# Small-head attention in units of four heads and 128 queries, value matmuls of two key chunks together, first loads inside the phase

**Trace summary.** One profiled execution on the slowest core, in us unless ns is written; L12 is line 12 of the kernel. 1 busy time (PEld: TensorE's weight loads), 2 busy tenths in 40 slices (PEclk: granted clock), 3 DMA queues, 4 the chain that ended last, 5 costly groups with the idle time before them and its releaser, 6 DMA issues. The chain is left out here.

```text
span 639.3 us, 8932 instructions; the slowest of 8 cores (635.1 to 639.3 us)
## 1 busy us (share of the span) xinstructions
PE 491.1 (77%) x3130; PEld 227.7 (36%) x3130; DVE 356.7 (56%) x771; ACT 326.6 (51%) x527; POOL 282.7 (44%) x208
## 2 busy tenths in 40 slices
PE   0399999873734899999999943285867999998486
PEld 0153333231621344444544422122533533322254
DVE  2688888103854665556565027423647988860174
ACT  1487777841333244444443513322646977779353
POOL 1067685301610057777877830020331776670024
PEclk9999999985556799999999965557885999999689
DMA  7300210004000100000000000001001011110000
GB/s 169 90 2 11 57 54 33 8 0 103 1 0 0 35 1 1 1 1 0 1 2 2 2 10 0 1 1 58 14 5 51 0 55 38 51 39 19 2 0 10
DMA packets 10318, 14.77 MB, mean 23 GB/s; under 512 B 3533, under 2 KB 4946, under 8 KB 10146
## 3 DMA queue, kind: packets, MB, share of 16 engines
q1 hardware_dynamic: 10274, 14.20, 8.7%
HBM read 14.07 MB, written 0.13 MB: 22 GB/s over the span
## 5 line engine op out<-in xcount | busy, mean ns | idle before, releaser
L553 DVE TENSOR_REDUCE a_mx<-a_ps_m 128x1 f32<-128x400 f32 (+1 forms) x256 | 140.1, 573 | 27.8 <-PE a_ps_m L398 24.9
L474 ACT ACTIVATE a_prob<-a_ps_s 128x1024 f32<-128x1024 f32 (+1 forms) x104 | 105.3, 1022 | 34.7 <-PE a_ps_s L372 32.4
L1134 DVE TENSOR_REDUCE a_mx<-a_ps_m 128x1 f32<-128x400 f32 (+1 forms) x128 | 70.8, 572 | 40.2 <-PE a_ps_m L1019 39.1
L398 PE MATMUL a_ps_m<-a_k,a_q_max 128*128 128x400 f16 (+1 forms) x256 | 85.3, 348 | 10.0 <-issue 4.9
L1082 ACT ACTIVATE a_prob<-a_ps_s 128x1024 f32<-128x1024 f32 (+1 forms) x56 | 53.9, 963 | 63.2 <-PE a_ps_s L996 62.5
L1184 POOL TENSOR_TENSOR a_sum_w<-a_sum_w,a_prob 128x1024 f32<-128x1024 f32 x32 | 75.2, 2350 | 13.8 <-ACT a_prob L1082 12.5
L384 PE MATMUL a_ps_o<-a_prob,a_v 128*32 128x256 f32 (+1 forms) x832 | 66.0, 391 | 1.8 <-ACT a_acc L519 1.6
L372 PE MATMUL a_ps_s<-a_q_exp,a_k 128*128 128x512 f16 (+1 forms) x208 | 62.2, 381 | 1.4 <-POOL a_q_exp L342 1.4
L1008 PE MATMUL a_ps_o<-a_prob,ctx_v 128*64 128x256 f32 (+1 forms) x416 | 57.3, 393 | 0.0
L242 POOL TENSOR_SCALAR a_raw_w<-a_raw_w 128x512 f32<-128x512 f32 (+1 forms) x24 | 36.7, 1528 | 35.0 <-ACT f_w L234 35.0
L398 PEld LDWEIGHTS a_ps_m<-a_k,a_q_max 128*128 128x128 f16 x256 | 25.1, 98 | 71.7 <-DVE a_mx L553 39.0
(11 more groups left out here) (376 smaller groups left out, 844.5 us busy)
## 6 DMA issues: line engine op xcount, KB each, us to landing
a_raw_w<-in_f_wg SPq DMA_DIRECT2D x7, 256.0 KB, 3.8
a_raw_w<-in_f_wu SPq DMA_DIRECT2D x7, 256.0 KB, 2.9
a_raw_w<-in_f_wd SPq DMA_DIRECT2D x7, 256.0 KB, 2.8
a0n_stage<-in_ctxT SPq DMA_DIRECT2D x2, 400.2 KB, 7.4
weights<-in_a_wq SPq DMA_DIRECT2D x2, 256.0 KB
weights<-in_a_wk_a SPq DMA_DIRECT2D x2, 256.0 KB
weights<-in_a_wv_a SPq DMA_DIRECT2D x2, 256.0 KB
weights<-in_f_we SPq DMA_DIRECT2D x1, 512.0 KB
```

Source lines behind the costliest of these rows:

```text
L398: nc.tensor.matmul(ps_m[op["count"]["mm"] % 2 ^ 1][:, 0:n], q_max[:, op["par"], op["j"], q * P:(q + 1) * P], k16[:, op["g"], k0:k0 + n], s ...
L474: nc.scalar.activation(prob[0:n, (op["count"]["qk"] - 1) % 4, :], ps_s[op["count"]["qk"] % 2 ^ 1][0:n, :], ACT.Exp).then_inc(ex, 1)
L553: nc.vector.reduce_max(mx[:, op["q"], op["j"], op["piece"]:op["piece"] + 1], ps_m[op["count"]["mm"] % 2 ^ 1][:, 0:n], AX.X).then_inc(mr, 1)
L1134: nc.vector.reduce_max(mx[:, op["q"], op["j"], op["piece"]:op["piece"] + 1], ps_m[(op["count"]["mm"] - 1) % MB][:, 0:n], AX.X).then_inc(mr, 1)
```

**Starting point.**

| | before |
|---|---|
| time, median of 3 runs | 641.2 us |
| the profiled execution: time; span of its slowest core | 641.08 us; 639.3 us |
| busy, slowest core: TensorE, VectorE, ScalarE, GpSimd | 77%, 56%, 51%, 44% of the span |
| maxima on VectorE (L553), both phases | 256, 140.1 us busy, 573 ns each |
| exponentials on ScalarE (L474), both phases | 104, 105.3 us busy, 1022 ns each |
| value matmuls on TensorE (L384), both phases | 832 records, 66.0 us busy, 391 ns each |

**Reference program.**

```python
qh = (q @ Wq + bq).reshape(B, LQ, 16, 8).transpose(0, 2, 1, 3)
kh = (k @ Wk + bk).reshape(B, LKV, 16, 8).transpose(0, 2, 1, 3)   # k = v = ctx_512, LKV = 1601
vh = (v @ Wv + bv).reshape(B, LKV, 16, 8).transpose(0, 2, 1, 3)
attn = softmax(einsum('bhqd,bhkd->bhqk', qh, kh) * 8 ** -0.5)
out = einsum('bhqk,bhkd->bhqd', attn, vh).transpose(0, 2, 1, 3).reshape(B, LQ, 128)
x = x + out @ Wo + bo          # _L0_xattn; the last one (_L3_xattn) has no biases
```

**Change tried.** A unit is now a group of four heads with 128 of the 256 queries, so there are eight, each with 16 M matmuls, seven steps (two key chunks each, the last with one) of S, an exponential of 128 x 1024, and the value products of two chunks in a row. A value product is 9 columns wide and streams 128 queries instead of 256. One query tile serves M and S; the negated maxima are copied into its rows by four one-row activations. V is projected for all heads at once with 144 columns, three chunks to a bank; a key piece leaves PSUM in one ScalarE pass, and GpSimd makes its second part from that. The layer norm and the first loads move into the phase's own block; the context is asked for in halves by ScalarE's queue at the start. In the last phase the first keys are projected ahead of the layer norm. The output of the first 128 queries is finished during the last unit. The diff, cut:

```diff
...
-def small_attention(nc, g, name, w, ahead, scale, has_bo, experts, context=False):
+def small_attention(nc, g, name, w, ahead, scale, experts, first=None):
...
+    G, HV, MROW = H // HG, DH + 1, 0
+    N = HG * P
+    SB, MB, PB, KB = 2, 2, 4, 6
+    CHUNKS = [list(range(2 * c, min(2 * c + 2, KT))) for c in range(-(-KT // 2))]
+    NCH = len(CHUNKS)
+    TRIPLES = [list(range(3 * c, min(3 * c + 3, KT))) for c in range(-(-KT // 3))]
+    HALVES = [(0, 801), (801, 800)]
...
-        layer_norm(nc, g, name + "n", ahead, context)
...
+        values = [dict(kind="V", triple=k) for k in range(len(TRIPLES))]
+        keys = [dict(kind="K", g=n, piece=k) for n in range(1, G) for k in range(NP_)]
...
+        for u in range(G * QT):
+            base = KT * u
+            window = base + head
...
+            pieces = [(j, k) for k in range(NP_) for j in range(HG)]
+            for i, (j, k) in enumerate(pieces):
+                timed.append((window + i * KT / len(pieces), dict(kind="M", j=j, piece=k, first=i == 0, **f)))
+            for k in range(NCH):
+                timed += [(base + 2 * k - 2, dict(kind="S", chunk=k, queries=q2, **f)), (base + 2 * min(k | 1, NCH - 1) + 0.5 + 0.01 * (k % 2), dict(kind="PV", chunk=k, **f))]
...
+            if first:
+                sp.dma_start(g.x[:, :, :], first["x"]).then_inc(x_in, 16)
+                sp.dma_start(g.cols[:, :], first["cols"]).then_inc(c_in, 16)
+                w.load_each(sp, "wk_a", "wk_b")
...
+            if first:
+                turn()
+            else:
+                for op in early[:NP_]:
+                    project_keys(op)
+                turn()
...
+                    if op["chunk"] == 0:
+
+                        pe.wait_ge(mf, at(op["queries"], "mf"))
+                        if op["u"] == 0:
+
+                            pe.wait_ge(k_zero, NP_)
+                            pe.wait_ge(pf, len(early) - NP_)
+
+                    pe.wait_ge(ex, at(op, "ex", SB))
+                    slot = ps_s[(op["count"]["qk"] - 1) % SB]
+                    for i, t in enumerate(CHUNKS[op["chunk"]]):
+                        n = rows(t)
+                        r = nc.tensor.matmul(slot[0:n, i * N:(i + 1) * N], k16[:, op["g"], t * P:t * P + n],
+                                             q16[:, op["g"], :, op["q"] * P:(op["q"] + 1) * P], start=True, stop=True)
...
-                    for j in range(HG):
-                        r = nc.tensor.matmul(ps_o[W * j:W * j + W, 0:S], v[0:n, op["g"], t, W * j:W * j + W],
-                                             prob[0:n, m % 4, j * S:(j + 1) * S], start=t == 0, stop=t == KT - 1)
+                    pe.wait_ge(ex, at(op, "pv", PB - SB))
+                    for i, t in enumerate(CHUNKS[op["chunk"]]):
+                        n = rows(t)
+                        for j in range(HG):
+                            h0 = (op["g"] * HG + j) * HV
+                            r = nc.tensor.matmul(ps_o[W * j:W * j + HV, 0:P], v[0:n, t, h0:h0 + HV],
+                                                 prob[0:n, m % PB, i * N + j * P:i * N + (j + 1) * P], start=t == 0, stop=t == KT - 1)
                     r.then_inc(pv, 1)
...
+            if first:
+                for h, (c0, n) in enumerate(HALVES):
+                    for part in range(2):
+                        act.dma_start(stage[part * DC:(part + 1) * DC, c0:c0 + n], first["ctxT"][:, c0:c0 + n]).then_inc(ctx_in[h], 16)
...
+                    nc.scalar.activation(kf[:, op["index"] % KB, 0:n], early_bank(op)[:, 0:n], ACT.Copy).then_inc(pf, 1)
...
+                    for j in range(HG):
+                        r0 = W * j + MROW
+                        r = nc.scalar.activation(q16[r0:r0 + 1, op["g"], j, op["q"] * P:(op["q"] + 1) * P], ps_w[r0:r0 + 1, 0:P], ACT.Copy)
+                    r.then_inc(mf, 1)
...
+                    nc.gpsimd.tensor_scalar(kneg[:, 0:n], kf[:, b, 0:n], g.cols[:, 2:3], None, ALU.mult).then_inc(kn, 1)
...
```

More of the change, by code:

```diff
@@ L90, in __init__ @@
     def __init__(self, nc, stack, name, sources, views, room):
-        self.tile, self.loads, start = {}, [], 0
+        self.tile, self.loads, self.each, start = {}, [], {}, 0
+        self.nc, self.stack, self.name, self.sources = nc, stack, name, sources
         self.arrived = stack.enter_context(nc.semaphore(f"{name}_weights"))
@@ L103, in tiles, with load_each @@
         return [self.tile[n] for n in names]
+    def load_each(self, sp, *names):
+        for n in names:
+            self.each[n] = self.stack.enter_context(self.nc.semaphore(f"{self.name}_{n}_here"))
+            sp.dma_start(self.tile[n], self.sources[n]).then_inc(self.each[n], 16)
     def load(self, sp):
@@ L107, in load, with layer_norm @@
             sp.dma_start(dst, src).then_inc(self.arrived, 16)
[L110 to L139, removed]
+def layer_norm(nc, g, name, ahead):
     with ExitStack() as c:
@@ L281, in small_attention @@
         split = ExpertSplit(nc, g, c, sem, name, experts)
-        layer_norm(nc, g, name + "n", ahead, context)
-        ps_s, ps_m = [pb(f"ps_s{i}", [P, 1024]) for i in range(2)], [pb(f"ps_m{i}", [P, 512]) for i in range(2)]
+        stage = sb("stage", [P, LK]) if first else None
+        ps_s, ps_m = [pb(f"ps_s{i}", [P, 2 * N]) for i in range(SB)], [pb(f"ps_m{i}", [P, 512]) for i in range(MB)]
         ps_o, ps_w = pb("ps_o", [P, 512]), pb("ps_w", [P, 512])
-        qk, ex, pv, mm, mr, nm = sem("scores"), sem("exped"), sem("pv"), sem("maxmm"), sem("maxed"), sem("negmax")
@@ L286, in small_attention @@
[L286 to L316, removed]
+        early_bank = lambda op: ps_s[op["bank"] // 2][:, op["bank"] % 2 * 512:op["bank"] % 2 * 512 + 512]
+        stats_done, moments_done, std_done = sem("stats_done"), sem("moments_done"), sem("std_done")
@@ new lines, in small_attention, with weights_here @@
+        mj, mf, ac, rc = sem("side"), sem("side_free"), sem("acc_out"), sem("recip")
+        if first:
+            x_in, c_in, id_in, v_in = sem("x_in"), sem("c_in"), sem("ident_in"), sem("ctx_v_in")
+            ctx_in, ctx_cast, ctx_split = [sem(f"ctx_in{h}") for h in range(2)], sem("ctx_cast"), sem("ctx_split")
+            made, ones_row = sem("made"), sem("ones_row")
+        def weights_here(engine, *names):
+            if first:
+                for n in names:
+                    engine.wait_ge(w.each[n], 16)
+            else:
+                engine.wait_ge(w.arrived, w.all)
@@ L319, in small_attention @@
-            timed.append((-KT - LEAD + 0.3 + i * 0.52, op))
+            op.update(bank=i % 4, place=i)
+            timed.append((head - 1 + 0.1 * i if i < 4 else head + 0.7 + (i - 4) * 0.72, op))
             if op["kind"] == "K":
[L321 to L329, removed]
@@ L344, in small_attention, with height @@
+        plan = Plan(timed, incs, dict(qk=0, ex=SB, pv=PB, mm=0, mr=MB, nm=0, mj=0, mf=1, ac=0, rc=0, pj=0, pf=0))
+        sides = {(op["kind"], op["u"]): op for op in plan.steps if op["kind"] == "Q2"}
+        def height(op):
+            return rows(CHUNKS[op["chunk"]][0])
         block = c.enter_context(nc.Block())
@@ L347, in _, with project_keys, turn @@
         def _(sp):
+            if first:
+                sp.dma_start(g.x[:, :, :], first["x"]).then_inc(x_in, 16)
+                sp.dma_start(g.cols[:, :], first["cols"]).then_inc(c_in, 16)
+                w.load_each(sp, "wk_a", "wk_b")
+                sp.dma_start(g.ident[:, :], first["ident"]).then_inc(id_in, 16)
+                w.load_each(sp, "wq", "bq", "wv_a", "wv_b", "wo", "bo")
+                sp.dma_start(g.ctx_v[:, :, :], first["ctxV"]).then_inc(v_in, 16)
+            ahead.load(sp)
             split.load(sp)
+            if first:
+                sp.wait_ge(v_in, 16)
         @block.tensor
         def _(pe):
-            pe.sem_inc(pv, 4)
-            pe.sem_inc(pf, 4)
-            pe.wait_ge(w.arrived, w.all)
-            pe.wait_ge(wsplit, 1)
+            pe.sem_inc(pv, PB)
+            def project_keys(op):
+                if first:
+                    pe.wait_ge(ctx_split, op["piece"] // 2 + 1)
+                    pe.wait_ge(ones_row, 1)
+                pe.wait_ge(wsplit, 1)
+                k0, n = PIECES[op["piece"]]
+                nc.tensor.matmul(early_bank(op)[:, 0:n], wk_a[:, op["g"], :], ctx_a[:, k0:k0 + n], start=True, stop=False)
+                nc.tensor.matmul(early_bank(op)[:, 0:n], wk_b[:, op["g"], :], ctx_b[:, k0:k0 + n], start=False, stop=True).then_inc(pj, 1)
+            def turn():
+                for t in range(NT):
+                    pe.wait_ge(xn_done, t + 1)
+                    if first and t == 0:
+                        pe.wait_ge(id_in, 16)
+                    nc.tensor.transpose(ps_o[:, t * P:(t + 1) * P], xn[:, t, :], g.ident[:, :]).then_inc(turned, 1)
+            if first:
+                turn()
+            else:
+                for op in early[:NP_]:
+                    project_keys(op)
+                turn()
             def emit(op):
```

(205 more changed lines are left out.)

231 lines of the change are left out of this document (79 added, 152 removed).

**Predicted.** Poor overlap before the exponentials, then TensorE's pace, then a serial tail were taken to bound the first and last phase. Changes of -19 and -9 us gave about 28 less, 613; predicted 612 us, between 590 and 631.

**Effect.** The kernel now needs 1.4% more time.

The change makes the kernel slower: 650.3 us (median of four runs) against 641.2, a ratio of 1.0135 with a 95% interval of 1.0104 to 1.0166. The forecast was 612.

The account below looks back on a forecast made before the run.

Parts of the forecast that it names:

- The start: Up to the first maxima matmul: context asked for at once and no barriers save 15 us in first phase, 5 in last.
- The fill: First maxima matmul to first exponential: half the maxima ahead, about half the ScalarE projection passes; 25 us become 14, 11 less per phase.
- The steady part: Maxima, scores and exponentials keep their sizes; value matmuls in twice the rounds lose 9 us in each phase.
- fixed cost of 0.07 us per round of four: Value matmuls: each round of four costs about 0.07 us extra; twice the rounds add 0.14 us per exponential, 7 to 8 per phase.
- The tail: Serial end of each phase: half the queries' output is done earlier, saving 2 us in each phase.
- The way to a slower end that was named: Sixteen halved value matmuls take 1.7 us, not 0.6, per exponential: some 115 us, ending near 715; slower by over 2%: 0.05.

**Why the prediction was wrong.**

The forecast was 612 us, faster; the change measured 650.3 us, 1.35% slower than 641.2. **Main cause: two waits between engines that each take their program in order, which the sum had no term for.** The larger is that GpSimd now splits every key piece in two passes, 1.3 and 0.9 us, 2.5 us from one piece to the next. With six staging buffers, ScalarE waits for a freed one. The first scores need two things from ScalarE that hang on this wait: the rows of the first unit's negated maxima, which were on their way through TensorE at 30.12 us and were copied at 36.88, and the PSUM banks that key pieces and scores share, the last of which was free at 36.98. The scores lost 11.7 us so over both phases. With twelve buffers and nothing else changed the kernel took 635.5 us, 14.8 less. The second is VectorE's four query writes in a row, 2 us without a maximum, while TensorE's program holds scores behind maxima matmuls that have no free bank. With the same writes one at a time between maxima, and the query projection two steps earlier, the kernel took 641.5 us, 8.8 less. Both waits also cost TensorE its clock: between the first exponential and the last copy of the two phases its cores ran at the half level, 1.2 GHz, for 11 to 18 us, against none before the change, 7 to 10 with twelve buffers, 4 to 8 with spread writes and none with both. With both edits the kernel took 627.9 us, below the 641.2 before the change. Either wait alone is about as large as the loss of 9.1 us, or larger. Of the 38 us between forecast and result the two make 22; the rest is in the points below, above all in the start.

The Trainium skill, "PSUM — Partial Sum Buffer", section "Engine vs sequencer instructions", says that the queues of ScalarE, VectorE and GpSimd are strictly first in, first out. The trace agrees: ScalarE's 1.09 us of one-row copies, ready to follow 30.12, ran behind the key copy of 36.47.

Point by point:

- **The start (up to the first maxima matmul), forecast 15 us less in the first phase and 5 in the last.** 11.5 less in the first; 0.6 more in the last, where the forecast was wrong. There the normed tokens are written by 479.94 us, but their transposes stand behind eight key matmuls in TensorE's program and run at 484.76, and the query tile then takes VectorE 1.97 us. This is read from the trace only; no run moved them.
- **The fill (from there to the first exponential), forecast 11 us less in each phase, because half the maxima stand ahead of the first exponential.** The size came out once the waits were gone: with twelve buffers and spread writes the fill is 13.5 and 15.1 us, where 14 were forecast from 25. The forecast gave no working for the 14, so this bears out the direction more than the sum. In the changed kernel the fill is 20.3 and 20.9, since halving ScalarE's passes put the other pass on GpSimd, whose time was not costed.
- **The steady part (the units, from the first exponential to the last value sum), forecast 9 us more in each phase, nearly all from value matmuls in twice the rounds.** The size and the reason were wrong: 18.3 and 16.3 us more, and the value matmuls became cheaper, 60.4 us busy against 66.0. The fixed cost of 0.07 us per round of four was misread. It was taken from 24 records in 1.82 us, but that stretch has a wait inside it: the last eight started at 592.76 us, after the last exponential had ended at 592.71. Measured, eight records before the change take 0.57 us, 16 halved ones 0.56 and 32 of these 1.00: the fixed cost belongs to the batch, about 0.12 us, and not to the round.
- **What else the steady part pays.** The maxima taken out of the fill come back. Before, the last group ran 13.4 us (122.0 to 135.4) without any maximum on VectorE. After, the last two units have the same work, but the earlier of them carries the last unit's 16 maxima, and they take 19.2 us (118.1 to 137.3). That is 5.8 us that the sum did not have (6.0 in the last phase): the fill's gain was counted whole, and about half of its 11 us only moved to the other end. With both waits gone the units still take about 12 us more than before (91.9 against 79.9 in the first phase): some 6 here, some 6 in the six units ahead, whose cause is open.
- **The tail (from there to the next norm), forecast 2 us less each.** 4.0 and 2.6 less.
- **The way to a slower end that was named, value matmuls no longer four abreast or with their weight loads in the open.** It did not happen: 32 records of 273 ns each ran in 1.00 us. The kernel became slower by a way that was not named.

**What to carry to other kernels.**

When work moves to a slower engine, multiply its time per piece by the pieces and look who waits for its buffers: an engine that runs in program order also holds back everything that stands behind that wait and every bank that its waiting inputs lie in, here the rows and the banks that the first scores needed. Work that must not stop a pacing engine is planned in pieces between its other work; here such a stop cost its own 2 us and, in 22 of 48 cases, TensorE's clock after it. And a smaller first unit shortens the fill but leaves the total as it was: the maxima that leave the front run under the last but one unit.

**What was not expected of the hardware.**

- On GpSimd the pass with one tensor and a column, 128 x 400 fp32 to fp16 (L701), took 1.28 us, longer than the sum of two tensors of that size (L704), 0.89 to 0.95 us.
- A ScalarE copy of one row of 128 took 0.27 us (L554, four in 1.09), as much as the copy of a 128 x 128 value sum (L561, 0.27 us): a row costs what a tile costs.
- After the stop, in which TensorE had no matmul from 31.6 to 38.0 us, the granted clock averaged 0.65 and 0.84 in the windows from 30 and from 40 us, between its full level of 2.4 GHz and the half, and a pair of scores took 1.04 us (38.02) in place of 0.59 to 0.60; without the stop the clock stayed at 1.00 there on the slowest core. A wait on another engine thus cost more than its own length.
- The query writes cost clock too. In the changed kernel the eight cores fell from 1.00 to 0.50 another 22 times in the two phases' units, each time 2.4 to 4.7 us after the first of four query writes in a row had begun; behind the write of 72.97 TensorE had no matmul for 2.16 us (75.72), and the clock was 0.50 from 77.3 to 80.7. With spread writes there was no such fall on any core.
